# Both FFNs: the first four gate/up blocks in TensorE's order on every engine; the first score tile over 128 keys

### What is the reference?

```python
x = x + attn_a(layernorm(x))   # one head, full attention, 2 x 512 tokens
x = x + ffn(layernorm(x))
x = x + attn_b(layernorm(x))   # 32 query heads, 8 key/value heads of 128, rotary, causal
x = x + ffn(layernorm(x))

def ffn(x, w_gate, w_up, w_down):          # inner width 1376
    xf = x / 128.0
    inter = silu(xf @ w_gate.T) * (xf @ w_up.T)
    inter_q = trunc(clip(inter * 128.0, -128.0, 127.0))
    return trunc(clip((inter_q @ w_down.T) * 128.0, -128.0, 127.0))
```

### What does the change do?

All engines take the first four blocks of each FFN in TensorE's order, `FIRST_BLOCKS`, and their chain slots go by the position in that order (p % 2) in place of the batch. GpSimd splits the weights of chunk 2 ahead of the sign product of the third block in that order; ScalarE rounds them in the third block, after three up products are there. TensorE waits for the gated product of the third block ahead of the fourth. The first score tile (k = 0) of attention b streams 128 keys where it streamed 256. Besides, steps change places in the tables of the first attention, and of the first two and the last unit of attention b; three of these swaps are shown.

```diff
 PE_ZERO = [
-    ("kv", 1, 0), ("s", 0, (0, 0)), ("s", 0, (0, 1)), ("kv", 1, 1), ("kv", 1, 2), ("s", 0, (0, 2)),
+    ("kv", 1, 0), ("s", 0, (0, 0)), ("kv", 1, 1), ("s", 0, (0, 1)), ("kv", 1, 2), ("s", 0, (0, 2)),
...
 PE_A = [
-    ("v", 0, 0), ("s", 0, 3), ("qkv", 1, 0), ("qkv", 1, 1), ("t", 0, 0), ("t", 0, 1), ("qkv", 1, 2),
-    ("pv", 0, 0), ("s", 1, 0), ("s", 1, 1), ("t", 0, 2), ("pv", 0, 1), ("t", 0, 3), ("v", 1, 0),
+    ("v", 0, 0), ("s", 0, 3), ("qkv", 1, 0), ("qkv", 1, 1), ("t", 0, 0), ("qkv", 1, 2), ("s", 1, 0),
+    ("t", 0, 1), ("pv", 0, 0), ("s", 1, 1), ("t", 0, 2), ("pv", 0, 1), ("t", 0, 3), ("v", 1, 0),
...
 DVE_A = [
-    ("bn", 0, 0), ("bn", 0, 1), ("var", 0, 0), ("bn", 0, 2), ("var", 0, 1), ("center", 0, 0),
+    ("bn", 0, 0), ("bn", 0, 1), ("var", 0, 0), ("var", 0, 1), ("center", 0, 0), ("bn", 0, 2),
...
+FIRST_BLOCKS = [(0, 0), (1, 0), (0, 1), (1, 1)]
...
 # GpSimd, ffn(n)
-    if not (last or isinstance(i, int) and i == 0):
+    if not last:
         gu_lo(n, i + 1, 1 - par)
...
-    chunk(0, 0)
-    chunk(1, 1)
+    for p in range(len(FIRST_BLOCKS)):
+        if p == 2:
+            gu_lo(n, 2, 0)
+        signs(f_steps * n + p + 1, p % 2)
...
 # ScalarE, ffn(n)
+    def block(p, slot, b, ups=None, weights=None):
+        done = NB * NI * n + p
+        if not (isinstance(p, int) and p == 0):
+            act.wait_ge(f_gate, done + 1)
+            silu(slot, b)
+        if weights is not None:
+            act.wait_ge(f_up, NB * NI * n + ups)
+            gu_hi(n, *weights)
+        need(act, f_sgd, f_steps * n + p - 1)
+        act.wait_ge(f_zd, done + 1)
+        magnitude(slot, f_z[:, slot, :], 1.0)
...
-    chunk(0, 0)
-    chunk(1, 1)
+    for p, (i, b) in enumerate(FIRST_BLOCKS):
+        block(p, p % 2, b, 3, (2, 0) if p == 2 else None)
...
 # VectorE, ffn(n)
+    def block(p, slot, b, before=None, down=None):
+        done = NB * NI * n + p
+        if not (isinstance(p, int) and p == 0):
+            dve.wait_ge(f_silu, done + 1)
+            dve.wait_ge(f_up, done + 1)
+            gated(slot, b)
+        if before is not None:
+            quantized(p - 1, 1 - slot, *before)
+        if down is not None:
+            down_split(*down)
+        truncate(f_steps * n + p + 1, slot)
...
-    chunk(0, 0)
-    chunk(1, 1)
+    for p, (i, b) in enumerate(FIRST_BLOCKS):
+        block(p, p % 2, b, FIRST_BLOCKS[p - 1] if p else None,
+              (p // 2, p // 2) if p % 2 == 0 else None)
...
 # TensorE, ffn(n)
-    need(pe, f_zd, done - 1)
+    if isinstance(i, int) and i == 1:
+        if b == 0:
+            continue
+        pe.wait_ge(f_zd, done)
+    else:
+        pe.wait_ge(f_zd, done - 1)
     for j in range(2):
-        if isinstance(i, int) and i == 1 and b == 0:
-            continue
         gate_up(b, j, i, par, bank[2 * b + j][:], (f_gate, f_up)[j])
...
 # TensorE, attention b, score tile k
-    w = max(2, k + 1) * P
+    w = (k + 1) * P
     at = slice(0, w) if k == 0 else slice(P, P + w)
```

More of the change, by code:

```diff
@@ L384, in build @@
         ACT_FIRST = [
-            ("ln", 0, ("c", 2, 6)), ("q_out", 0, 0), ("ln", 0, ("c", 2, 7)), ("q_out", 0, 1), ("k", 0, 0),
+            ("ln", 0, ("c", 2, 6)), ("ln", 0, ("c", 2, 7)), ("q_out", 0, 0), ("q_out", 0, 1), ("k", 0, 0),
             ("vT", 0, 0), ("v", 0, 0), ("q_out", 0, 2),
@@ L420, in build @@
             ("norm", 0, (1, 3)), ("norm", 0, (2, 0)), ("w", 0, 6), ("s", 0, (2, 0)), ("w", 0, 7), ("w", 0, 8),
[2 rows of a table removed]
-            ("norm", 0, (2, 3)), ("s", 0, (3, 0)), ("w", 2, 0), ("q_out", 1, 1), ("norm", 0, (3, 0)),
[1 row of a table added]
+            ("norm", 0, (2, 1)), ("norm", 0, (2, 2)), ("w", 2, 0), ("q_out", 1, 0), ("s", 0, (2, 3)),
+            ("pv", 0, (1, 1)), ("norm", 0, (2, 3)), ("s", 0, (3, 0)), ("q_out", 1, 1), ("norm", 0, (3, 0)),
             ("s", 0, (3, 1)), ("norm", 0, (3, 1)), ("t", 0, (2, 0)), ("w", 2, 1), ("s", 0, (3, 2)),
@@ L429, in build @@
         DVE_ZERO = [
-            ("q_out", 0, 3), ("scale", 0, (0, 0)), ("s", 0, (0, 0)), ("scale", 0, (0, 1)), ("s", 0, (0, 1)),
+            ("scale", 0, (0, 0)), ("s", 0, (0, 0)), ("scale", 0, (0, 1)), ("q_out", 0, 3), ("s", 0, (0, 1)),
             ("scale", 0, (0, 2)), ("s", 0, (0, 2)), ("scale", 0, (0, 3)), ("k_rot", 1, 0), ("s", 0, (0, 3)),
@@ L464, in build @@
             ("gu", 0, 0), ("norm", 0, (0, 0)), ("q_out", 0, 3), ("pv", -1, (2, 2)), ("s", 0, (0, 0)),
[2 rows of a table removed]
+            ("t", -1, (3, 0)), ("s", 0, (0, 1)), ("norm", 0, (0, 1)), ("t", -1, (3, 1)), ("s", 0, (0, 2)),
+            ("t", -1, (3, 2)), ("s", 0, (0, 3)), ("norm", 0, (0, 2)), ("norm", 0, (0, 3)), ("norm", 0, (1, 0)),
             ("t", -1, (3, 3)), ("ln", 0, ("c", 3, 0)), ("s", 0, (1, 0)), ("pv", -1, (3, 3)), ("t", 0, (0, 0)),
             ("ln", 0, ("c", 3, 1)), ("norm", 0, (1, 1)), ("s", 0, (1, 1)), ("pv", 0, (0, 0)), ("s", 0, (1, 2)),
-            ("norm", 0, (1, 2)), ("s", 0, (1, 3)), ("norm", 0, (1, 3)), ("norm", 0, (2, 0)), ("s", 0, (2, 0)),
+            ("s", 0, (1, 3)), ("norm", 0, (1, 2)), ("norm", 0, (1, 3)), ("norm", 0, (2, 0)), ("s", 0, (2, 0)),
             ("ln", 0, ("c", 3, 2)), ("t", 0, (1, 0)), ("t", 0, (1, 1)), ("s", 0, (2, 1)), ("norm", 0, (2, 1)),
[3 rows of a table removed]
-            ("norm", 0, (3, 2)), ("s", 0, (3, 3)), ("t", 0, (2, 2)), ("norm", 0, (3, 3)), ("s_end", 0, 0),
[3 rows of a table removed]
[7 rows of a table added]
         ]
@@ L555, in build @@
         PE_A = [
-            ("warm", 0, 16), ("warm", 0, 4), ("ln", 0, 0), ("ln", 0, 1), ("ln", 0, 2), ("warm", 0, 4),
+            ("warm", 0, 4), ("warm", 0, 16), ("ln", 0, 0), ("ln", 0, 1), ("ln", 0, 2), ("warm", 0, 4),
             ("ln", 0, 3), ("qkv", 0, 0), ("qkv", 0, 1), ("ln", 0, 4), ("warm", 0, 4), ("warm", 0, 4),
             ("ln", 0, 5), ("s", 0, 0), ("s", 0, 1), ("qkv", 0, 2), ("ln", 0, 6), ("ln", 0, 7), ("s", 0, 2),
[2 rows of a table removed]
[2 rows of a table added]
             ("pv", 0, 2), ("pv", 0, 3), ("s", 1, 2), ("s", 1, 3), ("y", 0, 0), ("y", 0, 1), ("t", 1, 0),
             ("y", 0, 2), ("y", 0, 3), ("t", 1, 1), ("pv", 1, 0), ("ln", 1, 0), ("t", 1, 2), ("pv", 1, 1),
[1 row of a table removed]
[1 row of a table added]
             ("y", 1, 1), ("y", 1, 2), ("y", 1, 3), ("gu", 0, 0), ("ln", 1, 4), ("gu", 0, 1), ("ln", 1, 5),
@@ L606, in build @@
             ("bn", 1, 6), ("center", 1, 4), ("var", 1, 5), ("var", 1, 6), ("bn", 1, 7), ("var", 1, 7),
-            ("ln", 1, 4), ("center", 1, 5), ("center", 1, 6), ("z", 0, 0), ("center", 1, 7), ("ln", 1, 5),
+            ("center", 1, 5), ("ln", 1, 4), ("center", 1, 6), ("z", 0, 0), ("center", 1, 7), ("ln", 1, 5),
             ("ln", 1, 6), ("ln", 1, 7),
@@ L658, in chunk @@
                         signs(f_steps * n + NB * i + b + 1, b)
-                chunk(0, 0)
-                chunk(1, 1)
-                with pool.Fori(1, NI // 2) as p:
+                for p in range(len(FIRST_BLOCKS)):
+                    if p == 2:
+                        gu_lo(n, 2, 0)
+                    signs(f_steps * n + p + 1, p % 2)
+                with pool.Fori(1, NI // 2) as q:
                     for par in range(2):
-                        chunk(2 * p + par, par)
+                        chunk(2 * q + par, par)
                 chunk(NI - 1, 0, last=True)
@@ L758, in run_a @@
                     act.wait_ge(f_gate, 1)
-                    silu(0)
+                    silu(0, 0)
                 elif what == "qk":
@@ L787, in run_a, with silu @@
                     act.activation(ao_hi[:, b, :], a_pv_bank(b)[:], ACT.Copy).then_inc(a_oh, 1)
-            def silu(b):
-                act.activation(f_sil[:, b, :], bank[2 * b][:], ACT.Silu, scale=1.0 / 128.0)\
+            def silu(slot, b):
+                act.activation(f_sil[:, slot, :], bank[2 * b][:], ACT.Silu, scale=1.0 / 128.0)\
                    .then_inc(f_silu, 1)
@@ L800, in ffn @@
             def ffn(n):
-                def chunk(i, par, last=False):
[L802 to L815, removed]
-                chunk(0, 0)
-                chunk(1, 1)
-                with act.Fori(1, NI // 2) as p:
+                def block(p, slot, b, ups=None, weights=None):
[9 more added lines that the diff above has]
+                    magnitude(slot, f_z[:, slot, :], 1.0)
+                def chunk(i, par, last=False):
+                    block(NB * i, 0, 0, NB * i, None if last else (i + 1, 1 - par))
+                    block(NB * i + 1, 1, 1)
+                for p, (i, b) in enumerate(FIRST_BLOCKS):
+                    block(p, p % 2, b, 3, (2, 0) if p == 2 else None)
+                with act.Fori(1, NI // 2) as q:
                     for par in range(2):
-                        chunk(2 * p + par, par)
+                        chunk(2 * q + par, par)
                 chunk(NI - 1, 0, last=True)
@@ L996, in run_a @@
                     dve.wait_ge(f_up, 1)
-                    gated(0)
+                    gated(0, 0)
                 elif what == "y":
```

(27 more changed lines are left out.)

### Where does the old version spend its time?

One profiled execution on the slowest core, in us unless ns is written; L12 is line 12 of the kernel. 1 busy time (PEld: TensorE's weight loads), 2 busy tenths in 40 slices (PEclk: granted clock), 3 DMA queues, 4 the chain that ended last, 5 costly groups with the idle time before them and its releaser, 6 DMA issues.

```text
span 1171.5 us, 18674 instructions
## 1 busy us (share of the span) xinstructions
PE 1144.5 (98%) x5646; PEld 951.0 (81%) x5646; DVE 851.4 (73%) x1998; ACT 659.7 (56%) x1493; POOL 457.9 (39%) x378
## 2 busy tenths in 40 slices
PE   8889999989999999999999999999999999999998
PEld 6767888768888888888888888888888887778886
DVE  6668776987767677676766776767777687688765
ACT  4633443337666666665766765766666677433421
POOL 4515543554433433432632532443343241145522
PEclk9999999999999999999999999999999999999999
DMA  5101211101101100110200110110110010022101
GB/s 175 46 27 64 72 63 45 46 10 46 36 10 37 46 10 18 45 27 0 63 27 0 48 33 9 36 45 9 36 42 12 11 54 1 27 81 61 56 18 54
DMA packets 24665, 45.22 MB, mean 39 GB/s; under 512 B 2864, under 2 KB 3120, under 8 KB 24624
## 3 DMA queue, kind: packets, MB, share of 16 engines
q1 hardware_dynamic: 23760, 43.40, 12.5%
q10 hardware_dynamic: 864, 1.31, 0.3%
HBM read 42.60 MB, written 2.10 MB: 38 GB/s over the span
## 4 chain that ended last, share of the span: by engine, by line
PE 88%; DVE 7%; POOL 2%; ACT 1%; issue 1%; DMA 0%; POOLq 0%; DVEq 0%; ACTq 0%
PE bank L1204 18%; PE bank L1206 18%; PE bank L1205 17%; PE bank L1212 16%; PE bank L1215 8%; PE bank L1445 6%; PE bank L1350 2%; PE bank L1349 2%; DVE xn_tmp L947 1%; PE bank L1224 1%; DVE stats L941 1%; POOL rstd L633 1%; DVE xn_lo L953 1%; DVE f_off L1016 1%; DVE f_val L1021 1%
## 5 line engine op out<-in xcount | busy, mean ns | idle before, releaser
L890 ACT ACTIVATE prob<-prob,nmax 128x128 f32<-128x128 f32 (+3 forms) x256 | 142.7, 557 | 54.7 <-DVE nmax L1164 54.5
L690 POOL TENSOR_TENSOR rq_cos<-rq_cos,rq_sin 128x512 f32<-128x512 f32 x64 | 82.8, 1293 | 209.5 <-DVE rq_sin L1143 209.5
L645 POOL TENSOR_TENSOR f_val<-f_val,f_sgn 128x512 f32<-128x512 f32 x59 | 76.2, 1292 | 184.0 <-DVE f_val L1021 184.0
L837 ACT ACTIVATE prob<-prob,rec 128x128 f32<-128x128 f32 (+3 forms) x256 | 137.8, 553 | 7.2 <-DVE rec L1188 7.1
L1204 PE MATMUL bank<-xn_hi,wgu_lo 128*128 128x512 f32 x352 | 137.9, 392 | 3.8 <-DVE f_z L1004 1.9
L899 ACT ACTIVATE pt_hi<-bank 128x512 fp32r<-128x512 f32 x160 | 94.3, 590 | 79.9 <-PE bank L1445 79.7
L1172 DVE TENSOR_TENSOR pt_lo<-bank,pt_hi 128x512 fp32r<-128x512 f32 x160 | 109.9, 689 | 40.4 <-ACT pt_hi L899 39.4
L1206 PE MATMUL bank<-xn_hi,wgu_hi 128*128 128x512 f32 x352 | 137.1, 390 | 0.0
L1205 PE MATMUL bank<-xn_lo,wgu_hi 128*128 128x512 f32 x352 | 137.0, 389 | 0.0
L1204 PE MATMUL bank<-xn_hi,wq_lo 128*128 128x512 f32 x256 | 104.8, 409 | 0.8 <-DVE xn_lo L953 0.8
L1164 DVE CUSTOM_DVE_ANT_0 prob<-bank,tab_m 128x256 f32<-128x256 f32 (+2 forms) x192 | 104.6, 545 | 0.3 <-issue 0.3
(11 more groups left out here) (147 smaller groups left out, 2933.4 us busy)
## 6 DMA issues: line engine op xcount, KB each, us to landing
raw<-weights SPq DMA_DIRECT2D x149, 256.0 KB, 2.7
out<-x SPq DMA_DIRECT2D x7, 256.0 KB, 2.0
x<-x ACTq DMA_DIRECT2D x4, 256.0 KB, 5.6
x<-x SPq DMA_DIRECT2D x4, 256.0 KB, 5.6
tab_q<-rope SPq DMA_DIRECT2D x1, 512.0 KB, 3.8
tab_m<-masks SPq DMA_DIRECT2D x1, 384.0 KB, 4.4
raw<-weights ACTq DMA_DIRECT2D x1, 256.0 KB, 5.9
a_bo<-bo SPq DMA_DIRECT2D x1, 256.0 KB, 7.9
```

The costliest lines, as they stand in the source:

```text
L690: pool.tensor_tensor(rq_cos[:, h % 2, :], rq_cos[:, h % 2, :], rq_sin[:, h % 2, :], ALU.add).then_inc(q_sum, 1)
L837: act.activation(prob[k % 2][:, h, 0:w], prob[k % 2][:, h, 0:w], ACT.Copy, scale=rec[:, k, h:h + 1]).then_inc(norm_done, 1)
L890: act.activation(prob[k % 2][:, h, 0:w], prob[k % 2][:, h, 0:w], ACT.Exp, bias=nmax[:, k, h:h + 1], scale=-1.0, accum_out=esum[:, k, h:h + ...
```

### How fast was the old version?

| | before |
|---|---|
| time, median of 3 (range) | 1174.7 us (1173.84 to 1174.86) |
| profiled execution: time / span | 1173.65 / 1171.5 us |
| TensorE busy | 1144.5 us (98% of the span) |
| VectorE, ScalarE, GpSimd busy | 73%, 56%, 39% |
| mean granted TensorE clock | 0.997 |
| chain that ended last: TensorE, VectorE, GpSimd | 88%, 7%, 2% |

### What was predicted before the run?

The prediction took TensorE to bound the kernel (1144.5 of 1171.5 us busy). 1174.7 less 2.3 us for the FFNs and 0.6 us for tile and reordered steps gave 1171.8 us, range 1169.3 to 1174.5.

### Faster or slower?

About level: a run takes 0.32% less time than it did.

| | before | changed |
|---|---|---|
| time, median of 12 (range) | 1175.22 us (1173.84 to 1176.89) | 1171.93 us (1170.65 to 1173.04) |
| ratio, 95% interval | | 0.9968 (0.9960 to 0.9976) |
| profiled execution: time / span | 1173.65 / 1171.5 us | 1172.48 / 1170.4 us |
| TensorE busy | 1144.5 us | 1144.0 us |
| mean granted clock | 0.997 | 0.992 |

A forecast was written before the change was run, and what follows sets the result against it.

The forecast's parts named there:

- the stop of TensorE in front of chunk 2 of each FFN: Head of each FFN: the 0.9 us stop and slow first matmul go, 1.2 us per FFN, 2.3 us for both.
- GpSimd's split came late: Chunk 2's split, at 89.87 behind the third block's sign product, would end near 88.5, over 3 us before it is wanted.
- the stop for `f_z` stays: Before each FFN's fourth block: 1.9 us for both FFNs stays, as that block needs the banks the third filled.
- a weight load every 0.11 us sets the pace of short products: 128-key tile: loads stand 0.11 us apart under 256-column products and 128-column transposes, so load spacing sets the pace.
- the narrower tile and the swapped steps together: Attention: the 128-key tile and the reordered steps were put at 0.6 us gain together.
- the tile itself: First score tile: 192 products shrink from 256 to 128 columns, giving 0 to 0.5 us.
- the swaps are worth some tenths either way: Attention: the reordered steps can give or cost some tenths of a us.
- The rival: 128-key tile: products at a quarter rate, 0.226 us each, 21.7 us more, near 1194 us; chance of slower 0.17.

### Why was the prediction right, and which term was mis-sized?

The forecast was 1171.8 us from 1174.7, by 2.3 us out of the FFNs and 0.6 us out of the rest; measured were 1171.93 us against 1175.22, 3.3 us less. That the time was met within 0.2 us is in part luck: the kernel before measured 0.5 us longer than the base of the forecast, and the gain was 0.4 us larger than the 2.9 us forecast.

The main cause is the stop of TensorE in front of chunk 2 of each FFN, where it waited for the low part of that chunk's weights. It was 0.9 us of waiting and a slow first product in each, and it is gone. Counted from TensorE's other stop, where it waits for the gated product `f_z` ahead of the fourth block, the first FFN is 1.18 us and the second 1.23 us shorter, 2.4 us for both, of the 3.3 us measured. With the edits of the FFN alone (256 keys and the step tables of before) the kernel took 1173.04 us against 1175.4.

- That GpSimd's split came late because it stood behind a sign product: right. It started at 89.87 before; in the changed kernel it starts level with the fourth block's first product (89.06 and 89.07, in a trace whose head is 3 us longer) and ends 2.8 us before TensorE wants it, where 3 us had been forecast. Moving that split and the rounding ahead of it, with the old block order and the old slots, gave a ratio of 0.9982 and 2.0 us in the two stretches. So when the split starts is the cause. The reordered blocks and alternated buffers add 0.4 us for both FFNs: without them the split for chunk 3 still ends only 0.1 us before TensorE takes its weights up, and the products there lose 0.2 us per FFN.
- That the stop for `f_z` stays, since the fourth block needs the banks of the third: right, 1.9 us before and after.
- That a weight load every 0.11 us sets the pace of short products: right for 128 columns, where loads start at 345.66, 345.77 and 345.88 us and each product 0.05 us behind its load. In the Trainium skill, "TensorE: Matmul & The Clock Gate", section "LDWEIGHTS (loading the stationary operand)", a load takes the number of columns divided by 1.2 in ns, an estimate of 107 ns for 128 columns. The trace agrees in the spacing, with 0.11 us between starts of 128-column products and of their loads, while the row of one load is 0.19 us long.
- That the narrower tile and the swapped steps together give 0.6 us, the tile itself 0 to 0.5: this term was mis-sized. The tile gave 1.2 to 1.3 us over the steady units, in three pairs of kernels that differ in it alone (683.91 to 682.65, 683.45 to 682.25, 683.20 to 682.01). The step that failed took the loads under 256-column products for 0.11 us apart, from a single distance (355.22 to 355.33); over six such products in a row they were 0.12 apart (0.72 us). So at 256 columns the width still counted by a hair: the six took 0.62 us at 128 columns, and a unit with twelve of them became 0.09 to 0.10 us shorter (1.25 us over 13 units).
- That the swaps are worth some tenths either way: the swaps alone had the ratio 1.0005 (0.9996 to 1.0014), and the whole change without them 0.9967 against 0.9968 with them. The times show no effect, in intervals of about 1 us to either side. In three pairs of traces the swaps cost 0.2 to 0.3 us in the first units of attention b and give 0.2 to 0.3 us back at its end, so they come out at about nothing.
- The rival, a 128-column product at a quarter of the rate and 21.7 us more: it did not come. The products start 0.11 us apart and not 0.226.

One gain was in no forecast. At the end of attention b, where VectorE leaves the loop over the units, it stood idle for 0.3 us in the four kernels with its old FFN code, and TensorE then waited 0.17 us for `prob`. In the four kernels with the new code both waits are gone, and the stretch behind the last `vT` transposes is 0.4 us shorter (73.02 us before, 72.63 with the FFN edits alone). Why VectorE stood idle the profile does not say, and no run tells.

The two FFNs, the tile and this end add up to 2.4 + 1.3 + 0.4 = 4.1 us, inside the interval of 2.8 to 4.7.

The traces by themselves would have misled: their spans differ by 1.2 us, as the trace of before happened to have a short head. Its first stop for `f_z` was over at 86.06 us, in seven other kernels, four of them with the same first steps, at 87.03 to 89.11. Comparing stretch by stretch behind the head, and several kernels instead of two, gave the sizes.

### What carries over to other kernels?

Where the engine that bounds the kernel stops at a chunk border, see who is first in line at the engine that releases it: here a 2.67 us split stood behind a sign product that TensorE was not waiting for, and moving it, with no other change of order, gave most of the gain. Before narrowing a matmul, read the distance of starts at the present width beside the distance of weight loads, to the hundredth: the difference, times the count, is all there is to gain. And size small changes by stretches between the same instructions, as a head that varies by 3 us hides them in the whole span.

### What did the runs show of the hardware?

In the attention, an fp32r product of 128 columns costs the same 0.11 us as a 128-column transpose with its own weights; at 256 columns it is 0.12 us and at 512 columns 0.23 us. Only one after a long product is cheaper, 0.06 us, and the next long one is 0.06 us dearer.

The first projection ran at half the clock in the changed kernel (granted 0.50 and 0.55 from 13 to 20 us) and at the full clock in the kernel before, behind the same 1.4 us wait for `xn_lo`. Between these two the stop ahead of it differed: TensorE's second group of transposes waited 2.6 us in the changed kernel and 0.9 us before. But the length of that stop does not decide: with 256 keys put back, the changed kernel waited 1.9 us there and ran the stretch at the full clock, and with the FFN edits alone the kernel waited 1.5 us and ran it at 0.50 and 0.64. So neither the change nor this stop explains the clock, and what does stays open. At 0.43 against 0.23 us a product, the eight or so slow ones cost 1.6 us.
